# Reordering the opening of a four-layer attention and expert kernel, and moving its weight copies to the end of routing

### What does this kernel compute?

```python
x = x + tanh(g_xattn[0]) * cosine_attention(layernorm(x), ctx)   # 16 heads; W_in projects q, k and v
x = x + tanh(g_ffn[0])   * experts(layernorm(x))                 # top 2 of 8, and one shared expert
x = x + tanh(g_xattn[1]) * softmax_attention(layernorm(x), ctx)  # causal, 16 heads; Wq, Wk, Wv, Wo
x = x + tanh(g_ffn[1])   * grouped_experts(layernorm(x))         # top 4 of 8, and one shared expert
```

### Which lines change?

SyncE loads W_in alone, then gamma and beta, then the other weights. ScalarE makes W_in's high part first and the other high parts, and the gates, after it has handed over the first input and context. VectorE takes the input's statistics and norm first, then W_in's remainder, the input's remainders, and the other weights' remainders; the scaling of the output weight and biases by the gates moves behind the key norms. TensorE waits for W_in's split alone before the first product, and for all splits at the second attention. The copies of the experts' weights into w0_all, the loads of wo and w1d, and the zero rows and pads move from the opening (SyncE's stage Q of the first group) to a stage F0 of the section ROUTED, behind the last group's loads of L0B.

```diff
@@ -448,6 +448,7 @@
         PD = ctx.enter_context(nc.psum_tensor("PD", [128, D_BANKS, 512], F32))
         PM = ctx.enter_context(nc.psum_tensor("PM", [128, 512], F32))
 
+        w_in_loaded, w_norm = sem("w_in_loaded"), sem("w_norm")
         w_proj = sem("w_proj")
         w_attn0 = sem("w_attn0")
         w_small = sem("w_small")
@@ -507,8 +508,8 @@
 
         cw_rows = nc.dram_tensor("cw_rows", (G, NB * E, S), F32, kind="Internal").ap()
 
-        SMALL = [(gamma_sb[:], ln_gamma.rearrange("(p a) -> p a", a=1)), (beta_sb[:], ln_beta.rearrange("(p a) -> p a", a=1)),
-                 (gates_in[:, 0:2], g_xattn.rearrange("(a n) -> a n", a=1).broadcast_to([128, 2])),
+        FIRST = [(gamma_sb[:], ln_gamma.rearrange("(p a) -> p a", a=1)), (beta_sb[:], ln_beta.rearrange("(p a) -> p a", a=1))]
+        SMALL = [(gates_in[:, 0:2], g_xattn.rearrange("(a n) -> a n", a=1).broadcast_to([128, 2])),
                  (gates_in[:, 2:4], g_ffn.rearrange("(a n) -> a n", a=1).broadcast_to([128, 2])),
                  (bias0_sb[:], b_out.rearrange("(a n) -> a n", a=1).broadcast_to([128, D])),
                  (bias1_sb[:], bo.rearrange("(a n) -> a n", a=1).broadcast_to([128, D])),
@@ -552,8 +553,11 @@
 
             def s_l0a(g, at):
                 if at.section == OPEN:
-                    for k, src in enumerate((w_in, wq, wk, wv)):
-                        sp.dma_start(w_whole[:, k, :], src).then_inc(w_proj, 16)
+                    sp.dma_start(w_whole[:, 0, :], w_in).then_inc(w_in_loaded, 16)
+                    for dst, src in FIRST:
+                        sp.dma_start(dst, src).then_inc(w_norm, 16)
+                    for k, src in enumerate((wq, wk, wv)):
+                        sp.dma_start(w_whole[:, 1 + k, :], src).then_inc(w_proj, 16)
                     for k, (routed, shared) in enumerate(((w1g, w1gs), (w1u, w1us))):
                         sp.dma_start(w1_whole[:, k, 0:N_W1 - 64].rearrange("p (u n) -> p u n", u=U1 - 1), routed).then_inc(w_proj, 16)
                         sp.dma_start(w1_whole[:, k, N_W1 - 64:N_W1], shared).then_inc(w_proj, 16)
@@ -571,7 +575,10 @@
                     load_logs(g, n)
                 for k in range(2):
                     load_scales(g, k)
-                if at.section == OPEN:
+
+            def s_f0(g, at):
+
+                if at.section == ROUTED:
                     for part, src in enumerate((w0g, w0u, w0d.rearrange("p u h d -> p u (h d)"))):
                         sp.dma_start(w0_all[:, :, part, :].rearrange("e p n -> p e n"), src).then_inc(w0_joined, 16)
                     sp.dma_start(wo_sb[:], wo).then_inc(w_attn1, 16)
@@ -699,7 +706,7 @@
             def s_c_before(g, at):
                 s_c(at.t if at.section == ATTN1 else g - 1, at)
 
-            run_stages(sp, {"N": s_n, "L0A": s_l0a, "Q": s_q, "LEAD": s_lead, "L0B": s_l0b, "W": s_w, "RT": s_rt, "XF": s_xf, "X": s_x,
+            run_stages(sp, {"N": s_n, "L0A": s_l0a, "Q": s_q, "LEAD": s_lead, "L0B": s_l0b, "F0": s_f0, "W": s_w, "RT": s_rt, "XF": s_xf, "X": s_x,
                             "XL": s_xl, "H": s_h, "L": s_l, "C": s_c_before, "CL": s_c_before, "FX": s_c})
             sp.wait_ge(out_written, 16 * G + 16)
             sp.wait_ge(scr_written, 16 * G)
@@ -949,12 +956,17 @@
 
         @block.scalar
         def _(act):
-            act.wait_ge(w_small, N_SMALL)
-            nc.scalar.activation(gates[:], gates_in[:], ACT.Tanh).then_inc(gated, 1)
-
-            act.wait_ge(w_proj, 16 * (4 + 2 * 2))
-            for hi, lo, whole in PARTS:
-                nc.scalar.activation(hi, whole, ACT.Copy).then_inc(w_hi, 1)
+            act.wait_ge(w_in_loaded, 16)
+            nc.scalar.activation(PARTS[0][0], PARTS[0][2], ACT.Copy).then_inc(w_hi, 1)
+            act.wait_ge(w_norm, 16 * len(FIRST))
+
+            def other_weights():
+                act.wait_ge(w_proj, 16 * (3 + 2 * 2))
+                for hi, lo, whole in PARTS[1:]:
+                    nc.scalar.activation(hi, whole, ACT.Copy).then_inc(w_hi, 1)
+                act.wait_ge(w_small, N_SMALL)
+                nc.scalar.activation(gates[:], gates_in[:], ACT.Tanh).then_inc(gated, 1)
+                act.wait_ge(w_lo, len(PARTS))
 
             def bank(at, k):
 
@@ -975,6 +987,8 @@
                     act.wait_ge(d_done, at.before()("d_done", later(s_job(BLK - RING + 1)) + 1))
                 for k in range(2):
                     inputs(at, k, bias=beta_sb[:, 0:1], scale=gamma_sb[:, 0:1])
+                if at.section == OPEN:
+                    other_weights()
 
                 def square(b):
                     act.wait_ge(d_done, at("d_done", 2 * b + 2))
@@ -1146,17 +1160,20 @@
         @block.vector
         def _(dve):
 
-            for k, (hi, lo, whole) in enumerate(PARTS):
-                dve.wait_ge(w_hi, k + 1)
-                nc.vector.tensor_tensor(lo, whole, hi.bitcast(F32), ALU.subtract).then_inc(w_lo, 1)
+            def lower_weights(parts):
+                for k in parts:
+                    hi, lo, whole = PARTS[k]
+                    dve.wait_ge(w_hi, k + 1)
+                    nc.vector.tensor_tensor(lo, whole, hi.bitcast(F32), ALU.subtract).then_inc(w_lo, 1)
+
+            def scale_attn0():
+                dve.wait_ge(gated, 1)
+                dve.wait_ge(w_attn0, 16)
+                nc.vector.tensor_scalar(wout_sb[:], wout_sb[:], gates[:, 0:1], 0.5, ALU.mult, ALU.mult).then_inc(scaled, 1)
+                nc.vector.tensor_scalar(bias0_sb[:], bias0_sb[:], gates[:, 0:1], None, ALU.mult).then_inc(scaled, 1)
+                nc.vector.tensor_scalar(bias1_sb[:], bias1_sb[:], gates[:, 1:2], None, ALU.mult).then_inc(scaled, 1)
 
             dve.wait_ge(const, N_CONST)
-            dve.wait_ge(gated, 1)
-            dve.wait_ge(w_attn0, 16)
-
-            nc.vector.tensor_scalar(wout_sb[:], wout_sb[:], gates[:, 0:1], 0.5, ALU.mult, ALU.mult).then_inc(scaled, 1)
-            nc.vector.tensor_scalar(bias0_sb[:], bias0_sb[:], gates[:, 0:1], None, ALU.mult).then_inc(scaled, 1)
-            nc.vector.tensor_scalar(bias1_sb[:], bias1_sb[:], gates[:, 1:2], None, ALU.mult).then_inc(scaled, 1)
 
             def scale_ffn0():
                 dve.wait_ge(w_ffn0, 48)
@@ -1232,7 +1249,9 @@
 
             def v_l0a(g, at):
                 if at.section == OPEN:
+                    lower_weights(range(1))
                     lower_parts(at)
+                    lower_weights(range(1, len(PARTS)))
 
                 def key_norms(b):
                     dve.wait_ge(vsq_ready, at("vsq", b + 1))
@@ -1249,6 +1268,8 @@
                         finish_norm(at.before(), x1, xn["F0"], 5, xn1_ready)
                 key_norms(NB - 2)
                 key_norms(NB - 1)
+                if at.section == OPEN:
+                    scale_attn0()
                 dve.wait_ge(kn2_ready, at("kn2", NB))
                 nc.vector.tensor_scalar(n2[0:SC, 1, :], nw[0:SC, 1, :], NORM2_MIN, None, ALU.max).then_inc(nrm, 1)
 
@@ -1761,7 +1782,6 @@
             def t_l0a(g, at):
                 if at.section == OPEN:
                     pe.wait_ge(const, N_CONST)
-                    pe.wait_ge(w_lo, len(PARTS))
                 pe.wait_ge(xn0_ready, at("xn0", -NB))
                 turn_tiles(at, 0, xn["L0A"], 128, S)
                 pe.wait_ge(xn0_ready, at("xn0"))
@@ -1772,6 +1792,8 @@
                     rows = slice(m * 128, (m + 1) * 128)
                     dst = a_bank(at, 2 + m)
                     if m == 0:
+                        if at.section == OPEN:
+                            pe.wait_ge(w_lo, 1)
                         pe.wait_ge(hi_ready, at("hi", 1))
                     product(dst, (win_hi[:, rows], win_lo[:, rows]), (xT[:], xT_lo[:]),
                             at("lo", 1) if m == 0 else None).then_inc(a_full, 1)
@@ -1888,6 +1910,7 @@
                 last.then_inc(m_full, 1)
 
             def t_kv(g, at):
+                pe.wait_ge(w_lo, len(PARTS))
                 pe.wait_ge(craw_loaded, at("craw_in"))
                 turn_tiles(at, a_job(at, "C"), c_raw, SC, SC)
                 for m in range(MT):
```

### What did one profiled run look like?

How to read it: one execution, slowest core, us unless ns; L and a number is a source line. 1 busy time by engine, 2 the same in 40 slices (tenths; PEclk the granted TensorE clock), 3 DMA queues, 4 the chain that set the end, 5 groups by cost and what they waited for, 6 DMA issues and landing times.

```text
span 2605.3 us, 58817 instructions
## 1 busy us (share of the span) xinstructions
PE 2198.6 (84%) x17578; PEld 1801.7 (69%) x17578; DVE 1733.6 (67%) x4109; ACT 1540.2 (59%) x4488; POOL 1172.2 (45%) x1375
## 2 busy tenths in 40 slices
PE   4678888888887888858997899999999999999995
PEld 2566666666666666647996777777777777777774
DVE  4466777676776677643334677787777777777873
ACT  3466666666666665622334767676766666677760
POOL 3244444444444444431224555455555555555541
PEclk9799999999999999978998899999999999999996
DMA  2644344343443333337774011101111111111121
GB/s 80 182 114 114 114 114 114 110 110 113 113 110 100 106 101 97 104 93 212 229 231 116 21 30 40 36 24 36 40 40 40 40 36 38 30 40 37 22 27 41
DMA packets 326350, 221.13 MB, mean 85 GB/s; under 512 B 31328, under 2 KB 303776, under 8 KB 326304
## 3 DMA queue, kind: packets, MB, share of 16 engines
q1 hardware_dynamic: 310848, 173.62, 24.4%
q0 software_dynamic: 14368, 46.42, 6.6%
q10 hardware_dynamic: 1088, 0.52, 0.1%
HBM read 189.80 MB, written 34.22 MB: 86 GB/s over the span
## 4 chain that ended last, share of the span: by engine, by line
PE 31%; issue 30%; POOL 19%; DVE 9%; ACT 5%; DMA 4%; SPq 1%; POOLq 1%; DVEq 0%; ACTq 0%
POOL xs L828 5%; PE PD L1824 4%; PE PM L1833 4%; POOL v_sb L803 3%; PE PA L1985 3%; POOL rst L767 3%; PE PD L2105 2%; PE PA L2119 2%; PE PD L2119 2%; DMA ws<-cw_rows 2%; PE PD L1854 2%; POOL er L916 2%; PE PD L1748 1%; DVE nw L1239 1%; DVE v_sb L1244 1%
## 5 line engine op out<-in xcount | busy, mean ns | idle before, releaser
L916 POOL TENSOR_TENSOR er<-er,rrc 128x480 f32<-128x480 f32 x256 | 259.1, 1017 | 403.4 <-DVE rrc L1406 403.4
L1076 ACT ACTIVATE er<-er,nmx 128x120 f32<-128x120 f32 x1024 | 389.2, 385 | 59.2 <-DVE nmx L1363 58.2
L1024 ACT ACTIVATE er<-er,zk 120x128 f32<-120x128 f32 x1024 | 307.4, 387 | 140.3 <-DMA er<-scratch 139.9
L1824 PE MATMUL PD<-pT_hid,v_sb 120*64 120x128 f32 x3840 | 283.8, 296 | 43.9 <-DVE pT_hid L1304 25.8
L1824 PEld LDWEIGHTS PD<-pT_hid,v_sb 120*64 120x64 f32 x3840 | 225.7, 147 | 76.3 <-DVE pT_hid L1304 27.9
L1833 PE MATMUL PM<-wout_sb,oT 128*128 128x128 f32 x1024 | 161.2, 309 | 111.7 <-DVE oT L1323 111.7
L1833 PEld LDWEIGHTS PM<-wout_sb,oT 128*128 128x128 f32 x1024 | 138.7, 212 | 127.4 <-DVE oT L1323 116.4
L803 POOL TENSOR_TENSOR v_sb<-v_sb,rkh 120x1024 f32<-120x1024 f32 x64 | 119.7, 1902 | 219.9 <-DVE sel L1547 210.4
L1304 DVE SCALAR_TENSOR_TENSOR pT_hid<-er,PD 120x512 f32<-120x512 f32 x256 | 167.0, 683 | 64.9 <-ACT er L1024 40.3
L1076 ACT ACTIVATION_READ_ACCUMULATOR er<-er,nmx 128x1 f32 x1024 | 195.6, 191 | 0.0
L1359 DVE TENSOR_TENSOR er<-PD,mask_sum 128x480 f32<-128x480 f32 x256 | 164.2, 641 | 24.4 <-PE PD L1855 22.6
(11 more groups left out here) (314 smaller groups left out, 6144.6 us busy)
## 6 DMA issues: line engine op xcount, KB each, us to landing
er<-scratch SPq DMA_DIRECT2D x256, 240.0 KB, 4.3
ab<-scratch SPq DMA_DIRECT2D x256, 128.0 KB, 3.0
ws<-w_all POOLq DMA_DIRECT2D x74, 384.0 KB, 3.5
ws<-cw_rows SPq DMA_DIRECT2D x64, 256.0 KB, 4.8
xs_in<-xs SPq DMA_DIRECT2D x75, 128.0 KB, 3.3
ys<-ys_sb SPq DMA_DIRECT2D x74, 128.0 KB, 2.3
x_in<-x_kept SPq DMA_DIRECT2D x17, 256.0 KB, 2.6
x_in<-x SPq DMA_DIRECT2D x16, 256.0 KB
```

Source lines behind the costliest of these rows:

```text
L916: pool.tensor_tensor(blk, blk, rrc[:, n % RING, :].unsqueeze(2).broadcast_to([128, HB, SC]), ALU.mult).then_inc(pnorm, 1)
L1024: last = nc.scalar.activation(row, row, ACT.Tanh, bias=zk[:, head:head + 1])
L1076: last = nc.scalar.activation(row, row, ACT.Exp, bias=nmx[:, n % RING, i:i + 1], scale=-1.0, accum_out=rsm[:, n % RING, i:i + 1])
L1824: last = pe.matmul(dst[64 * (i % 2):64 * (i % 2) + 64, (i // 2) * S:(i // 2 + 1) * S], v_sb[:, b, h * DH:(h + 1) * DH], pT[:, (2 * k + i % ...
```

### How long did it take before?

| what | value |
|---|---|
| time, median of 3 | 2607.2 us (2603.13 to 2613.38) |
| the profiled execution's own time | 2606.93 us |
| its span | 2605.3 us |
| TensorE matmul busy | 2198.6 us, 84% |
| VectorE busy | 1733.6 us, 67% |
| ScalarE busy | 1540.2 us, 59% |
| GpSimd busy | 1172.2 us, 45% |
| chain that ended last: TensorE, issue, GpSimd, VectorE | 31%, 30%, 19%, 9% |
| moved by DMA | 221.13 MB, mean 85 GB/s |
| mean granted TensorE clock, share of full speed | 0.937 |

### Faster or slower?

Run time went down by 1.4%.

The changed kernel took 2573.84 us (median of four runs, 2570.39 to 2576.55) against 2610.01 us (four runs, 2603.13 to 2613.38) for the kernel before beside it: a ratio of 0.9862, with a 95% interval of 0.9841 to 0.9882, or 36 us less. The profiled execution took 2571.49 us with a span of 2569.9 us, at a mean granted TensorE clock of 0.939. The work is the same: TensorE is busy for 2198.5 us, VectorE for 1735.1 us and ScalarE for 1540.6 us, and 221.13 MB are moved.

The account below looks back on a forecast made before the run. The prediction took the opening to be bound by loads, with VectorE's statistics behind weight splits and scaling. It summed 14 (opening) + 17 (moved block) - 2 (contention) = 29 us off 2607.2, so 2578 us, range 2565 to 2591.

Parts of the forecast that it names:

- The opening: Start of the kernel: statistics and first projection begin some 16 us earlier, less 2 us charged, so 14 us gained.
- the other weights' splits and the moved scaling: Opening: five splits take about 5 us on VectorE, but TensorE fills free banks meanwhile, so only 2 us charged.
- The move of the block: First group's attention: without the block of copies, pads and late weights, 17 us of ScalarE's 18.09 us idle return.
- SyncE's order of issue: First group's attention: SyncE issues the block from 68.72 us, so the next logs leave only at 88.62 us.
- Contention at the routing: Last group's routing: the moved block ends about when the scatter of the rows starts, charged at 2 us.
- 39 us as open: Last group's routing: from SyncE's last scales by about 1128 us to the pads at 1167.33 us, for the block.

### Why was the prediction right, and which terms were mis-sized?

The prediction was 2578 us in a range of 2565 to 2591 us, and the kernel took 2573.84 us: right, with a gain of 36 us where 29 was forecast.

- The main cause of the gain is that the block of expert-weight copies, pads and late weights no longer holds up the loads of the first group's attention. There VectorE waited 23.54 us for the second group's input, and TensorE 21.21 us behind it; after the change these are 3.81 and 0.94 us, and the stretch from SyncE's first store of a group's norms to its second shrinks from 86.75 to 66.45 us, by 20.3 us. With the move alone the kernel took 2585.90 us against 2606.22 us, and that stretch 64.54 us.
- The opening was put at 16 us earlier less 2 us for the other weights' splits and the moved scaling, so 14 us. It gave 14.66 us. The shift was 16.25 us at the statistics and still 16.03 us at the last sum of the key norms, so in their new place the splits cost next to nothing. The scaling of the output weight and the biases, which now lies on the path ahead of the norms' clamp, takes 0.9 us of it; four small products behind it, which took 0.66 us at a granted clock of 1.00, take 1.12 us at 0.50 after the change. With all splits ahead of the first product and the rest of the new order kept, the first norms were stored at 47.17 us instead of 44.24 us: the splits' place is worth 2.9 us, the rest of the order 11.7 us.
- The move of the block was put at 17 us, from ScalarE's wait of 18.09 us for the logs. The gain was 20.3 us, and the step was wrong: the wait that ended last was VectorE's, for the next group's input, which stands in VectorE's program ahead of the multiply that TensorE needs. When the block stood behind those logs but ahead of the input, ScalarE's wait for them was gone and 18.4 us were lost all the same in that stretch. ScalarE's wait was not free, though. It ended at 92.94 us, 3.93 us ahead of VectorE's, and its first four activations take 1.28 us; VectorE took up what they give at 104.68 us. With the input early and the logs late it could have had them at some 94.2 us, so by these rows, as an estimate, about 10 of the 20.3 us would have stayed. No run tried that. That 17 came so near is in part luck: the two waits stood side by side behind one block.
- The prediction charged the cost to what stands behind the block in SyncE's order of issue. That order is not needed for it: with the block issued by GpSimd on its own queue, and the input issued at 58.02 us, 16.9 of the 20.3 us were lost again, and the kernel took 2590.26 us. The transfers themselves hold up the loads beside them: the DMA share was 1.02 from 64 to 76 us in that run, and two of SyncE's loads took 10.31 us to issue instead of 0.96 us. That the 20 us which SyncE spent on issuing the block before the change have the same cause is likely, but not shown. The Trainium skill states, under "DMA: Bandwidth & Descriptors", section "Issuing engines are not separate DMA queues", that transfers started by different engines end up on the same 16 DMA engines and interleave. This run agrees, with its 16.9 us.
- Contention at the routing was charged at 2 us. It was nothing: the pads were issued 35.01 us earlier than before and the first rows loaded 35.08 us earlier, where the 16th group's norms had been 34.87 us earlier. The views of two like stretches, each from the end of SyncE's last loads of scales (columns: busy time of TensorE, its weight load, VectorE, ScalarE and GpSimd with instruction counts, then granted clock, DMA share and GB/s), show why. Before the change:

```profile
1128.00:1148.00 20.00, 13.27 (x72) 8.62 (x71) 7.86 (x24) 2.02 (x4) 1.24 (x2) 0.74 0.05 14
```

After the change:

```profile
1093.00:1113.00 20.00, 13.23 (x73) 8.68 (x72) 7.92 (x24) 2.02 (x4) 1.24 (x2) 0.74 0.99 303
```

  The DMA engines went from a share of 0.05 to 0.99 and the computing engines did not change by more than 0.06 us; the one wait for a transfer in those 20 us is VectorE's for a scale, 0.7 us in both. The prediction counted 39 us as open, up to the pads. SyncE's own next store came 22.4 us after the last scales (1128.22 to 1150.67 us before the change), and the block took 20.0 us of that to issue. How much more the gap would hold was not tried.

### What carries over to other kernels?

A bulk transfer can delay the loads that stand beside it on the DMA engines, whichever engine issues it (16.9 of 20.3 us here), so move it to a stretch whose DMA share is near zero, rather than to another queue. To price it, follow the idle time of the busiest engine back through program order: here TensorE's 21.21 us led through a multiply on VectorE to a load for the next group, not to the wait that ScalarE showed. Then ask which wait would have come next, since both have to go for the whole gain. In an opening, begin what needs only the input as soon as the input is there, and let preparations for later stages fill the waits behind it.

### What was not expected of the hardware?

A queue of its own did not shield the first group's loads: while GpSimd's 21 transfers ran, the DMA share was 1.02 from 64 to 76 us, and an input of 256 KB issued at 58.02 us could be used only at 70.54 us. The other way round, 20 us of DMA at 303 GB/s did not slow TensorE, VectorE, ScalarE or GpSimd measurably in the routing. TensorE's clock also charged for the wait: the granted clock had reached 0.97 from 77.0 to 77.6 us, just before TensorE fell idle for 21.21 us, and the eight products of the output projection behind that took 2.08 us at 0.50; after the change the same eight took 1.16 us at 1.00.
